# Layer 0 of a two-layer graph network: edge slots of four tiles packed into three columns

## What was changed

Each tile now owns 94 slots (CAP), and the four tiles of a group lie end to end in three columns of 126 rows (SL). Two tiles cross a column's border, so that the scatter has six parts (PARTS). Rows 126 and 127 of the scatter carry the biases: row 126 has a one in each one-hot, row 127 the node's count, which is stored to DRAM once and loaded each group. The arrays `shift` move the sorted slots into the packed order by 12 matmuls in the setup. The overflow flag is now set above 94 edges in a tile.

```diff
+    CAP = 94
+    SL = 126
+    SK = SL + 2
+    TJ = 3
+    PARTS = ((0, 0, 0), (1, 1, -32), (2, 1, 62), (3, 2, 30), (1, 0, 94), (2, 2, -64))
...
 # SyncE
+            def l0_loadC(g, s):
+                sp.dma_start(oh[SL + 1:SK, s, 0:TG, :], cnt_d[...]).then_inc(cntl[s], 16)
...
 # GpSimd, setup
-            nc.gpsimd.memset(bias_p[:], 0.0)
+            for k, d in enumerate(SHIFTS):          # five
+                nc.gpsimd.affine_select(out=shift[:, k, :], in_=ones[:], compare_op=ALU.is_equal, fill=0.0, base=-d,
+                                        pattern=[[1, P]], channel_multiplier=-1)
...
-            for j in range(BP):                     # the biases in three bf16 parts
...
+            nc.gpsimd.tensor_scalar(bias_at[:, 0, :], bias_f[:, 0, D:2 * D], ident[:, SL:SL + 1], None, ALU.mult)
...
 # GpSimd, layer 0
-                    gathers(g + 3, 1 - s, x_d, D, gat, gidx_rdy)
+                    gathers(g + 3, 1 - s, x_d, SL, TJ, gat, gidx_rdy)
...
 # VectorE
-            L(v.tensor_scalar(junk[:, 0, 0:ND], rank0[:], float(P) - 0.5, None, ALU.is_gt))
+            L(v.tensor_scalar(junk[:, 0, 0:ND], rank0[:], float(CAP) - 0.5, None, ALU.is_gt))
...
-                v.tensor_tensor(oh[:, s], iota[:].unsqueeze(1).broadcast_to([P, TG, P]),
-                                loc0[:, bass.ds(g * TG, TG)].unsqueeze(2).broadcast_to([P, TG, P]), ALU.is_equal).then_inc(oh_rdy, 1)
+                v.tensor_tensor(oh[0:SL, s], iota[0:SL].unsqueeze(1).broadcast_to([SL, 6, P]),
+                                loc6[0:SL, :, bass.ds(g, 1)].broadcast_to([SL, 6, P]), ALU.is_equal).then_inc(oh_rdy, 1)
...
-                v.tensor_tensor(dT[:], gxT, bank(2).rearrange("p (t n) -> p t n", t=TG),
-                                ALU.subtract).then_inc(dT_sb, 1)
+                v.tensor_tensor(dTs[:, 0:TG * CAP], gxT[:, 0:TG * CAP], bank(2)[:, 0:TG * CAP], ALU.subtract).then_inc(dT_sb, 1)
...
 # TensorE, layer 0
-                for t in range(TG):
-                    last = nc.tensor.transpose(bank(1)[:, t * P:(t + 1) * P], gx[:, s, t, :], ident[:])
+                for t in range(TJ):
+                    last = nc.tensor.transpose(bank(1)[:, t * SL:(t + 1) * SL], gx[0:SL, s, t, :], ident[0:SL, 0:SL])
...
                 for t in range(TG):
-                    last = mm(bank(2)[:, t * P:(t + 1) * P], xg[:, s, t, :], ohT[:, t, :], start=True, stop=True)
+                    last = mm(bank(2)[:, t * CAP:(t + 1) * CAP], xg[:, s, t, :], ohT[:, t, :], start=True, stop=True)
...
-                mm(bank(3), wnT[:], dT[:].rearrange("p t n -> p (t n)"), start=True, stop=True).then_inc(hd_ps, 1)
+                mm(bank(3)[:, 0:TJ * SL], wnT[:], dTs, start=True, stop=True).then_inc(hd_ps, 1)
...
-                for t in range(TG):
-                    mm(bank(4)[:, t * P:(t + 1) * P], dT[:, t, :], wsum[:], start=(t == 0), stop=True, skip_group_check=True)
+                for t in range(TJ):
+                    mm(bank(4)[0:SL, t * P:(t + 1) * P], dTs[:, t * SL:(t + 1) * SL], wsum[:], start=(t == 0), stop=True, skip_group_check=True)
...                                                  # the same with hds and wabs
-                for b in (6, 7):
-                    mm(bank(b), bias_on[0:96, :], bias_p[0:96].rearrange("p a n -> p (a n)"), start=True, stop=True, skip_group_check=True)
                 for t in range(TG):
-                    mm(psum[:, 3072 + 256 * t:3072 + 256 * (t + 1)], xT[s][:, t, :], wz[:], start=False, stop=True, skip_group_check=True)
+                    mm(psum[:, 3072 + 256 * t:3072 + 256 * (t + 1)], xT[s][:, t, :], wz[:], start=(t % 2 == 0), stop=True, skip_group_check=True)
...
-            def scatter(g, s):
+            def scatter(g, s, half):
                 pe.wait_ge(oh_rdy, g + 1)
+                pe.wait_ge(cntl[s], 16 * (g // 2 + 1) if half is None else half * 16)
                 pe.wait_ge(pay_sb, g + 1)
...
-                for t in range(TG):
-                    last = mm(z2(t), oh[:, s, t, :], pay[:, t, :], start=False, stop=True, skip_group_check=True)
+                for k, (t, j, d) in enumerate(PARTS):
+                    rows = SK if k < TG else SL
+                    last = mm(z2(t), oh[0:rows, s, k, :], pay[0:rows, j, :], start=False, stop=True, skip_group_check=True)
...
 # ScalarE, layer 0
-                copy4(pay[:], 4).then_inc(pay_sb, 1)
+                a.copy(pay[0:SL, 0:TJ], bank(4)[0:SL, 0:TJ * P].rearrange("p (t n) -> p t n", t=TJ)).then_inc(pay_sb, 1)
...                                                  # gxT and hd: TJ * SL columns instead of 512
```

More of the change, by code:

```diff
@@ L39, in build @@
     HALF = 2048
+    CAP = 94
+    SL = 126
+    SK = SL + 2
+    TJ = 3
+    MAIN = (0, 1, 1, 2)
+    PARTS = ((0, 0, 0), (1, 1, -32), (2, 1, 62), (3, 2, 30), (1, 0, 94), (2, 2, -64))
+    SHIFTS = (94, -32, 62, -64, 30)
     EPS = 1e-5
-    BP = 3
     assert E % P > 1 and 2 * ND <= 512 and P < ND <= 2 * P
@@ L46, in build @@
     h2_d = nc.dram_tensor("h2_scratch", (N, W), f32).ap()
-    rows_d = nc.dram_tensor("rows_scratch", (1, NPAD), f16).ap()
+    rows_d = nc.dram_tensor("rows_scratch", (1, NT * CAP), f16).ap()
+    cnt_d = nc.dram_tensor("counts_scratch", (1, NPAD), f32).ap()
     acc0_d = nc.dram_tensor("acc0_scratch", (NPAD + P, D), f32).ap()
@@ L102, in build @@
         bias_f = sb("bias_f", [P, 2, 2 * D])
-        bias_p = sb("bias_p", [P, 2, 2 * D], bf16)
-        bias_mask = sb("bias_mask", [P, 3])
-        bias_on = sb("bias_on", [P, P], bf16)
+        bias_at = sb("bias_at", [P, 2, D])
+        bias_tmp = sb("bias_tmp", [P, D])
+        cnt = sb("cnt", [P, NT])
         vec_row = sb("vec_row", [1, 4 * D + 3])
@@ L165, in build @@
         occ = sb("occ", [P, NT])
-        idx0 = sb("idx0", [P, NT], i32)
+        loc6 = sort_area[:, 4096:4096 + 6 * NG].rearrange("p (k g) -> p k g", k=6)
+        idx3 = sort_area[:, 4700:4700 + TJ * NG].bitcast(i32).rearrange("p (j g) -> p j g", j=TJ)
+        locz = slot_hi
         loc0 = sb("loc0", [P, NT])
@@ L197, in build @@
         gidx = sb("gidx", [P, 2, TG], i32)
-        oh = sb("oh", [P, 2, TG, P])
+        oh = sb("oh", [P, 2, 6, P])
         tile_hi = oh[:].rearrange("p s t n -> p (s t n)")[:, 0:CB * NT // 2].bitcast(f16).rearrange("p (c n) -> p c n", c=CB)
-        ohT = sb("ohT", [P, TG, P])
+        ohT = sb("ohT", [P, TG, CAP])
         xT = [sb(f"xT{s}", [P, TG, P])[:] for s in range(2)]
@@ L205, in build @@
         s2T = sb("s2T", [P, TG, P])
-        locb = sb("locb", [P, 2, TG * P], f16)
+        locb = sb("locb", [P, 2, TG * CAP], f16)
         p2 = sb("p2", [P, TG, D])
@@ L228, in build @@
         pay = s1T
-        gxT = sort_area[:, 0:512].rearrange("p (t n) -> p t n", t=TG)
+        gxT = sort_area[:, 0:TJ * SL]
+        shift = nat_area[:, 0:640].rearrange("p (k n) -> p k n", k=5)
+        cntT = sort_area[:, 512:1024].rearrange("p (b n) -> p b n", b=4)
+        dTs = dT[:].rearrange("p t n -> p (t n)")[:, 0:TJ * SL]
+        hds = hd[:].rearrange("p t n -> p (t n)")[:, 0:TJ * SL]
         resid = (res, s2T)
-        bias_cur = hd[:].rearrange("p t n -> p (t n)").rearrange("p (a n) -> p a n", a=2)
-        bias_hi = s1T[:].rearrange("p t n -> p (t n)")[:, 0:2 * D].bitcast(bf16).rearrange("p (a n) -> p a n", a=2)
-        bias_t = s2T[:].rearrange("p t n -> p (t n)")[:, 0:2 * D]
         bcolw = dT[:, 0:2, :]
@@ L262, in build @@
         b_chain = sem("bias_steps")
-        bsplit = sem("biases_split")
+        brow_rdy = sem("bias_rows_masked")
+        reserved = sem("reserved_slots_set")
+        pk_idx = sem("packed_indices_in_psum")
+        pk_loc = sem("packed_rows_in_psum")
+        pk_rd = sem("packed_rows_read")
+        cnt_rdy = sem("counts_ready")
+        cnt_ps = sem("counts_transposed")
+        cnt_sb = sem("counts_copied")
+        cnt_st = sem("counts_stored")
+        cntl = [sem(f"l0_counts_loaded{s}") for s in range(2)]
         bcol_w = sem("bias_columns_widened")
@@ L448, in _ @@
                 n = min(P, NT - b * P)
-                sp.dma_start(rows_d[0:1, b * P * P:(b * P + n) * P].rearrange("i (t p) -> t (i p)", p=P),
-                             statT[0:n, b, :]).then_inc(rows_st, 16)
+                sp.dma_start(rows_d[0:1, b * P * CAP:(b * P + n) * CAP].rearrange("i (t p) -> t (i p)", p=CAP),
+                             statT[0:n, b, 0:CAP]).then_inc(rows_st, 16)
             sp.wait_ge(flagged, 1)
@@ L468, in l0_load @@
                     sp.wait_ge(ohT_rdy, g - 1)
-                sp.dma_start(locb[:, s, :], rows_d[0:1, bass.ds(g * (P * TG), P * TG)].broadcast_to([P, P * TG])).then_inc(rl[s], 16)
+                sp.dma_start(locb[:, s, :], rows_d[0:1, bass.ds(g * (CAP * TG), CAP * TG)].broadcast_to([P, CAP * TG])).then_inc(rl[s], 16)
                 if not (isinstance(g, int) and g < 2):
@@ L487, in l0_loadT @@
                     sp.dma_start(to, xT_d[:, bass.ds(g * (P * TG), P * TG)]).then_inc(xTl[s], 16)
+            def l0_loadC(g, s):
```

(109 more changed lines are left out.)

## What the kernel has to compute

```python
h = features @ W_neigh.T + b_neigh
h_src = h[src]
edge_feats = abs(h[dst] - h_src)
new_h = concatenate([h_src, edge_feats]) @ W_edge.T + b_edge
seg_sum = segment_sum(new_h, dst); cnt = segment_sum(ones, dst)
s = (h + seg_sum) / maximum(cnt, 1.0)
z = concatenate([features, s]) @ W_lin.T + b_lin
x = layernorm(x + z)
...                                   # layer 1, and a second layernorm
```

## Where the time went without the edit

| | |
|---|---|
| median of 3 runs | 1794.87 us (1794.23 to 1796.43) |
| profiled execution, its own time | 1792.01 us |
| span of that execution | 1790.2 us |
| PE busy | 1645.6 us (92%), 11364 matmuls |
| DVE busy | 1527.5 us (85%) |
| ACT busy | 1210.9 us (68%) |
| POOL busy | 1350.7 us (75%) |
| setup; layer 0; layer 1, in the span | to about 360 us; to about 1060 us; the rest |

### Profiler output for the unedited kernel

The page is one execution under the profiler, slowest core; times in us unless marked ns, Lnnn a source line. Parts: engine busy times, 40 slices in busy tenths (PEclk is TensorE's granted clock), DMA queues, the critical chain, the costliest instruction groups (busy, mean ns, idle before and its releaser), DMA issues.

```text
span 1790.2 us, 48783 instructions
## 1 busy us (share of the span) xinstructions
PE 1645.6 (92%) x11364; PEld 1340.4 (75%) x11364; DVE 1527.5 (85%) x7634; ACT 1210.9 (68%) x3559; POOL 1350.7 (75%) x1545
## 2 busy tenths in 40 slices
PE   2669999589999999999999968999999999999996
PEld 1445555378888888888888857888878878888874
DVE  9879999768777777777777767999999999999997
ACT  1426666346666666666666655888888888888887
POOL 8108999977777777777777737888888888888883
PEclk8559999889999999999999989999999999999998
DMA  1000000047777777787777744544444544544542
GB/s 44 1 1 0 0 0 0 25 117 180 187 185 189 187 183 189 185 185 189 187 188 183 188 126 109 134 125 131 135 125 130 135 125 130 136 125 130 135 125 70
DMA packets 366376, 220.27 MB, mean 123 GB/s; under 512 B 31902, under 2 KB 345801, under 8 KB 366342
## 3 DMA queue, kind: packets, MB, share of 16 engines
q1 hardware_dynamic: 340323, 193.73, 42.6%
q0 software_dynamic: 25088, 25.85, 5.9%
q10 hardware_dynamic: 931, 0.30, 0.1%
HBM read 168.26 MB, written 77.10 MB: 137 GB/s over the span
## 4 chain that ended last, share of the span: by engine, by line
PE 53%; DVE 15%; POOL 12%; issue 9%; ACT 8%; DVEq 1%; ACTq 1%; DMA 0%; POOLq 0%; SPq 0%
PE psum L1598 9%; ACT sort_area L1922 7%; POOL src_oh L644 6%; PE psum L1683 5%; PE psum L1612 5%; PE psum L1578 5%; PE psum L1571 4%; PE psum L1584 4%; PE psum L1587 4%; PE psum L1676 4%; PE psum L1669 4%; POOL dinv L650 3%; DVE nat_area L1251 3%; DVE sort_area L1262 3%; PE psum L1562 2%
## 5 line engine op out<-in xcount | busy, mean ns | idle before, releaser
L699 POOL DMA_INDIRECT gx<-h_scratch,gidx x392 | 435.6, 1111 | 118.5 <-issue 104.3
L699 POOL DMA_INDIRECT gx<-in_x,gidx x392 | 420.9, 1074 | 115.3 <-issue 90.0
L1911 ACT ACTIVATE sort_area<-psum,gates 128x128 f32<-128x128 f32 x1176 | 313.8, 398 | 3.2
L1251 DVE SCALAR_TENSOR_TENSOR nat_area<-psum,vec 128x128 f16<-128x128 f32 x1176 | 255.3, 284 | 0.1
L1696 PE MATMUL psum<-sort_area,ident 128*128 128x512 f32 x392 | 186.5, 599 | 6.4 <-ACT sort_area L1911 6.4
L1598 PE MATMUL psum<-wz,xT 128*128 128x256 f32 x784 | 185.2, 378 | 0.0
L644 POOL TENSOR_SCALAR src_oh<-iota,sort_s 128x128 f16<-128x128 f32 x200 | 121.4, 614 | 84.3 <-ACT sort_s L1799 84.3
L1598 PEld LDWEIGHTS psum<-wz,xT 128*128 128x128 f32 x784 | 148.3, 189 | 30.2
L1825 ACT ACTIVATE s1T<-psum 128x512 f32<-128x512 f32 x196 | 117.1, 598 | 71.7 <-PE psum L1587 52.5
L1669 PE MATMUL psum<-oh,gx 128*128 128x128 f32 x784 | 152.8, 277 | 3.9 <-DMA gx<-h_scratch,gidx 3.9
L1676 PE MATMUL psum<-own,h1g 128*128 128x128 f32 x784 | 152.6, 277 | 0.0
(11 more groups left out here) (371 smaller groups left out, 4496.0 us busy)
## 6 DMA issues: line engine op xcount, KB each, us to landing
h_scratch<-h2g SPq DMA_DIRECT2D x97, 258.0 KB
xg<-in_x SPq DMA_DIRECT2D x97, 256.0 KB, 3.8
xT<-in_xT SPq DMA_DIRECT2D x97, 256.0 KB
h_scratch<-h1g SPq DMA_DIRECT2D x97, 256.0 KB
h1g<-h_scratch SPq DMA_DIRECT2D x97, 256.0 KB
out<-sort_area SPq DMA_DIRECT2D x97, 256.0 KB, 2.2
h2g<-h_scratch SPq DMA_DIRECT2D x49, 258.0 KB
locb<-rows_scratch SPq DMA_DIRECT2D x98, 128.0 KB
```

The lines of the kernel that those rows point to most:

```text
L699: nc.gpsimd.indirect_dma_start(out=gx[:, s, t, 0:width], out_offset=None, in_=table, in_offset=bass.IndirectOffsetOnAxis(ap=gidx[:, s, t:t ...
L1251: last = v.scalar_tensor_tensor(dot_junk[:, k, t, :], bank(2 + 3 * s + k)[:, t * P:(t + 1) * P], 0.0, vec[:, k * D:(k + 1) * D], ALU.max, ...
L1911: last = a.activation(ay[:, k, t, :], bank(2 + 3 * s + k)[:, t * P:(t + 1) * P], ACT.Relu, scale=gates[:, k, t:t + 1])
```

## A guess before measuring

TensorE's own work was taken to bound layer 0, with about -0.82 us in each of 98 groups and 0.03 of stalls. 1794.9 - 79 + 2 gave about 1718 us; the prediction was 1716 us, range 1700 to 1742.

## Timing with the edit

New time over old: 0.9592, so faster.

The changed kernel took 1722.87 us, the median of 4 runs (1721.08 to 1725.34), against 1795.65 us for the kernel before, measured beside it (median of 4): the ratio is 0.9592, 95% interval [0.9576, 0.9609]. It is 4.1% faster, some 73 us.

What follows compares the result with a forecast made beforehand.

Steps and rivals of the forecast that it cites:

- The sum of TensorE's terms: Layer 0, each group: TensorE's removed and added pieces sum to about -0.82 us, from 7.03 to 6.2 us.
- The spread of own rows: Layer 0, TensorE: 94 columns per weight instead of 128 would save 0.24 us by columns, but about 0.05 was counted.
- The other engines nearly bind then: Layer 0: at 6.2 us a group for TensorE, the loop through VectorE closes only slightly sooner, at 6.0 to 6.1 us.
- 0.03 us of stalls a group: Layer 0: allowance for TensorE's waits on other engines in each of 98 groups, 0.03 us.
- the loop from the scatter over VectorE's residual and difference back to the edge product: Layer 0 hand-over between TensorE and VectorE, with edge product 0.63 and scatter 1.33 us, closing at about 6.0 to 6.1 us.
- the term outside the loop: Outside layer 0's 98 groups: mask selects cost about 3 us, a shorter gather wait gives 1 back, +2 in all.
- five mask selects ahead of the first matmuls: Setup, GpSimd: five added selects of some 0.55 us each, estimated to cost about 3 us.
- the shorter wait for gathers: First groups: they wait for three gathers instead of four, -1 us.
- The loop term: Layer 0's 98 groups together: about -79 us.
- its own sum, 1718: Whole kernel: 1794.9 - 79 + 2, about 1718 us, while the stated prediction was 1716 us.

## Looking back

### Why the prediction was right, and where a step of it was off

The forecast was 1716 us (1700 to 1742); the measured time is 1722.87. The main cause is the one that the prediction named. TensorE sets the pace of layer 0 and has less to do in each of the 98 groups: two bias matmuls (0.43 us), two payload matmuls (0.46), one transpose (0.12) and a quarter of the edge product (0.22) fall away, and two scatter matmuls (0.45) are added. Its own work in a group went from 7.03 to 6.24 us, and the 97 steps of the layer from 683.55 to 615.71 us.

- The sum of TensorE's terms, "about 6.2 us a group", held: undisturbed groups take 6.24 us. With the packing alone, and the biases still made by their two matmuls, all steady groups take 6.65 us, which is this sum with the bias matmuls (0.43) in it.
- The spread of own rows, 94 columns instead of 128, was expected to gain almost nothing because each float32 instruction also loads its weights. It went from 0.89 to 0.87 us for eight instructions. With the operands exchanged, so that 94 columns are the weights and still 94 are streamed, it took 0.67 us. A streamed width below the weights' width buys little. The Trainium skill, "TensorE: Matmul & The Clock Gate", section "LDWEIGHTS (loading the stationary operand)", gives a load as its columns divided by 1.2 in ns, 107 for 128 columns and 78 for 94; the runs show 109 and 84 ns from one instruction to the next, so they agree roughly.
- "The other engines nearly bind then", with 0.03 us of stalls a group: shown, and a little worse. The steady groups alternate between 6.24 and 6.33 us, 6.285 on average. The forecast let the loop from the scatter over VectorE's residual and difference back to the edge product close at 6.0 to 6.1 us, below TensorE's sum; in every second group it closes at 6.33, as the difference ends 4.04 us after the scatter's end, and the edge product's weight load waits for it (21 times in 40 groups). Without the two border parts of the scatter TensorE has 0.44 us less to do and the group still takes 6.23 us on average: in every second group GpSimd's third gather takes 1.73 us instead of 1.07, `rstd` waits behind it, VectorE waits for `rstd`, and TensorE for VectorE. With the operands of the spread exchanged, the first weight load of the next matmuls (x times its weights) waited for the residual, and all but 0.02 us a group of the 0.20 that had been saved was lost (6.20 and 6.33 us in turn); that kernel took 1721.96 us.
- Not foreseen: GpSimd's gathers are a part of the gain. With the biases on reserved rows alone, GpSimd's four gathers and one `rstd` fill 6.71 us and hold the group at 6.77 us on average, though TensorE would need 6.55; that kernel took 1771.83 us. The packing alone took 1761.83. Apart they gain about 24 and 34 us, together 73. Most of the difference lies in layer 0's loop, where they gain 21.6 and 35.1 us apart and 67.8 together: the packing takes the fourth gather away and with it the limit that the bias half ran into.
- The step that failed is the term outside the loop, a cost of 2 us (3 for five mask selects ahead of the first matmuls, less 1 for the shorter wait for gathers). The mask selects did cost about what I said: TensorE's first matmul began at 18.68 instead of 16.59 us. But I left out what the diff removes there, GpSimd's split of the biases, because no engine waited for it. While it ran, VectorE's one-hots of the placing stage took 0.56 us each instead of 0.42. With the split put back into the changed kernel it took 1730.34 us, 7.5 us more, and layer 0's first scatter began 7.9 us later. The setup gave 6.0 us in the trace instead of costing 2; that figure holds to some 4 us only, as two other kernels with the changed kernel's setup began layer 0's scatters 3.7 and 5.1 us later than it did.
- The loop term was too large: 67.8 us measured, 79 forecast (98 groups at 0.82 less 0.03 of stalls would have been 77). The steady groups gave 0.745 us each. The first six steps gave 1.1 us in all (44.1 to 43.0 us): VectorE prepares layer 1's tables there, and it had been the limit in two of those groups already. These six steps took 43.0 to 44.5 us in all seven kernels, also in the one with 0.44 us less for TensorE in each (43.6).
- What follows layer 0's last scatter took 3.0 us more, which the forecast did not have. In layer 1 every fourth group takes 7.13 us instead of 7.00, the others 7.10 as before. It comes with the biases on reserved rows and not with the packing: these groups take 7.13 us in the kernel with the biases alone, and 7.00 in the one with the packing alone. What in that half does it stays open.

That 1716 came within 7 us of 1722.87 is partly luck: the setup's 8 us one way stand against 11 us of the loop and 3 us of layer 1 the other way. The forecast also lies 2 us below its own sum, 1718, without a reason given.

### What to carry to other kernels

When work is taken off the engine that binds, the gain is what its own pieces add up to, down to the next engine's round; count that round too. Here GpSimd's lay at 6.7 us with four gathers, and that kept the biases' half from giving its full gain alone. With three gathers the loop over VectorE closed at 6.33 us in every second group. Take out the limit of the second engine together with that of the first. Work that nobody waits for can still cost time, if it slows the engine beside it: look at the mean time of one instruction on VectorE while GpSimd works, not only at the waits. And streaming fewer columns than the weights have gains less than the columns say.

### What the runs showed of the hardware

VectorE's float16 tensor-tensor of 128x512 with both inputs in SBUF took 0.42 us on average in the changed kernel, with GpSimd idle, and 0.56 us with the split put back, while GpSimd did elementwise work. The Trainium skill, "GPSIMD Engine Reference", section "1. Specifications", says that GpSimd's SBUF interface is shared with VectorE, with contention for VectorE instructions that have two SBUF inputs. The 0.56 against 0.42 us agree with that, and putting the split back into the changed kernel turns it on. A row gather issued by GpSimd mostly took the engine 1.07 us and 0.30 us of issue behind it, whether it had 128 or 126 index rows. In the kernel without the border parts of the scatter, the third gather of every second group took 1.73 us, and no run shows why.
